# Two expert results per token: summed in DRAM by the scatters instead of on VectorE after a load

## The chip, the cores and the metric
The kernel runs on one core of a Trainium2 chip. The metric is the device time of one execution in microseconds (us). TensorE (PE) multiplies matrices, VectorE (DVE), ScalarE (ACT) and GpSimd (POOL) work on tiles of 128 partitions, and SyncE (SP) only issues transfers (DMAs). The profile calls the queues of transfer issues SPq, ACTq and POOLq.

## The reference
16 x 512 = 8192 tokens of width 256 go through an attention block with a layer norm before and after it, then through a mixture of 8 experts of which each token takes 2:

```python
x = x + _layernorm(_L0_attn_ref(_layernorm(x, axis=-1), ...), axis=-1)
x = x + _layernorm(_L0_ffn_ref(_layernorm(x, axis=-1), ...), axis=-1)
...
weights_BSK, indices_BSK = jax.lax.top_k(probs_BSE, TOP_K)
norm_weights_BSK = jax.nn.softmax(weights_BSK, axis=-1)
...
fuse_BSEF = act_BSEF * up_BSEF
down_BSED = jnp.einsum('BSEF,EFD->BSED', fuse_BSEF, kernel_down_EFD)
out_BSD = jnp.einsum('BSED,BSE->BSD', down_BSED, full_weights_BSE)
```

The second line is what the change is about: the weighted results of a token's two experts are added, normed, and added to x (called x2 in the kernel: the residual).

## The kernel before
It has five stages, each a block at whose end the engines meet.

1. `prepare_weights` (to about 29 us) turns and splits the attention weights, builds constants, clears the zero rows of `xn2_d`, and fills `table_d`, the list from which the experts read their tokens, with filler entries. An entry is a row of four numbers: the token, its weight, and the row to which the result goes. Fillers point at a zero row and at dump rows.
2. `attention` (to about 1420 us) runs a software pipeline over 16 blocks of 512 tokens. One iteration of the loop does different steps of several blocks. SyncE's queue carries the trips of q and k through DRAM (`write_qk`, `stack`) and the trip of the row maxima (`max_rows`: `a_mt` to `mt_d`, wait, `mt_d` to `q_st`), on which the second score product (`stp`, L686) waits. GpSimd's queue loads x and y and stores y, x2 and xn2. At the end of an iteration it enters the tokens of an older block into `table_d` by eight indirect transfers (L510). The destination row, in `W["where"]`, is k x T + token for the k-th expert of a token, so that the two results of a token go to two rows of `pair_d`.
3. `route` (to about 1474 us) loads and splits the expert weights and works out which tile belongs to which expert.
4. `experts` (to about 2098 us) runs 72 tiles of 256 entries. For a tile, SyncE loads its entries (`e_pair`), GpSimd gathers the tokens (`e_xg`, L1227, two transfers of 128 rows), TensorE projects (`ps_g`, `ps_u`), ScalarE and VectorE make `e_h`, TensorE projects down (`ps_y`), ScalarE weights (`e_yw`, L1338, two halves), and GpSimd scatters (L1235, two transfers of 128 rows of 1 KB to `pair_d`). GpSimd's order is: gather for the tile three ahead, then scatter of this tile. After the first eight entry loads SyncE loads the first 12 blocks of x2 into SBUF (`x2_ahead`, L1215, in the profile `x_ahead<-x_d`).
5. `finish` (L1382) goes over 16 blocks of 512 tokens with three sets of buffers (D = 3). SyncE loads both expert results of a block (L1412) and, from block 12 on, its x2 (L1416). VectorE adds the results into `f_s` (L1461), takes statistics (L1464, L1467) and, one block behind, makes the shift `f_nb` (L1454). GpSimd makes `f_rs` from the variance: epsilon (L1425), power (L1427), scale (L1429); and one block behind it adds the residual (L1441) over all 1024 columns. ScalarE norms (L1481) in place and issues the store of the block before (L1476). The order on each engine is that of the code; nothing reorders it.

Of the kernel before, what the change touches and what calls it, by code (L numbers as in the profile page):

```python
# [43 lines left out]
def clears(T):  # L44

    return 1 + -(-(E * region(T) // P) // (5 * P))


def prepare_weights(nc, W, x, w_qkv, b_qkv, w_out, b_out, gamma, beta, xn2_d, table_d, cleared):


    with ExitStack() as ctx:
# [32 lines left out]
        zeros = sb("zeros", [P, 512], F16)  # L85
        filler = sb("filler", [P, 5, P, 4], I32)
        dest_base, dest_first = sb("dest_base", [P, 1], I32), sb("dest_first", [P, 1])
# [4 lines left out]
        with nc.Block() as block:  # L92
            @block.sync
            def _(sp):
# [20 lines left out]
                sp.dma_start(xn2_d[T:, :], zeros[:]).then_inc(cleared, 16)  # L115
                table = table_d.rearrange("(p r) c -> p (r c)", p=P)
                sp.wait_ge(filler_step, 13)
# [6 lines left out]
            def _(pool):  # L124
# [9 lines left out]
                nc.gpsimd.iota(dest_base[:], pattern=[[0, 1]], base=0, channel_multiplier=1).then_inc(filler_step, 1)  # L134
                pool.wait_ge(filler_step, 8)
# [69 lines left out]
            def _(dve):  # L205
# [3 lines left out]
                dve.wait_ge(filler_step, 8)  # L209
                nc.vector.tensor_scalar(filler[:, :, :, 2], filler[:, :, :, 2], DUMP - 1, None, ALU.bitwise_and).then_inc(filler_step, 1)  # L210
                nc.vector.tensor_scalar(dest_base[:], dest_base[:], 4, None, ALU.arith_shift_right).then_inc(filler_step, 1)
                dve.wait_ge(filler_step, 10)
                nc.vector.tensor_copy(dest_first[:], dest_base[:]).then_inc(filler_step, 1)
                dve.wait_ge(filler_step, 11)
                nc.vector.tensor_scalar(dest_first[:], dest_first[:], float(DUMP), float(KE * T), ALU.mult, ALU.add).then_inc(filler_step, 1)
                dve.wait_ge(filler_step, 12)
                nc.vector.tensor_scalar(filler[:, :, :, 2], filler[:, :, :, 2], dest_first[:], None, ALU.add).then_inc(filler_step, 1)
# [65 lines left out]
def attention(nc, W, x, y_d, x2_d, xn2_d, table_d, qk_d, mt_d, router, w_src, w_max, cleared):  # L283
# [6 lines left out]
    with ExitStack() as ctx:  # L290
# [53 lines left out]
        wr_in = sem("wr_in")  # L344
# [60 lines left out]
        with nc.Block() as block:  # L405
            @block.sync
            def _(sp):
# [34 lines left out]
                def body(b):  # L442
# [527 lines left out]
def shared(nc, ctx):  # L970

    def sb(name, shape, dt=F32):
# [9 lines left out]
        "xa": sb("xa", [P, 4, 256]), "x_first": ctx.enter_context(nc.semaphore("x_first")),  # L982
# [14 lines left out]
DUMP = 2048  # L997
# [151 lines left out]
def experts(nc, R, table_d, xn2_d, pair_d, x2_d, T):  # L1149
# [6 lines left out]
    with ExitStack() as ctx:  # L1156
# [46 lines left out]
        with nc.Block() as block:  # L1203
# [16 lines left out]
            def _(pool):  # L1220
# [156 lines left out]
def ahead(T):  # L1377

    return min(T // 512, 12)


def finish(nc, R, pair_d, x2_d, out, T):  # L1382


    N, D = T // 512, 3
    with ExitStack() as ctx:
# [6 lines left out]
        acc, xs = sb("acc", [P, D, KE, 4, 256]), sb("xs", [P, D, 4, 256])  # L1393
        s, o = sb("s", [P, D, 4, 256]), sb("o", [P, D, 4, 256])
        raw, st, rs = sb("raw", [P, D, 4, 6]), sb("st", [P, D, 4, 2]), sb("rs", [P, D, 4])
        nb = sb("nb", [P, D, 4])
        acc_in, xs_in = [sem(f"acc_in{k}") for k in range(D)], [sem(f"xs_in{k}") for k in range(D)]
        out_done = [sem(f"out_done{k}") for k in range(D)]
        added, bn, agg, rstd, shift = sem("added"), sem("bn"), sem("agg"), sem("rstd"), sem("shift")
        normed, summed = sem("normed"), sem("summed")  # L1400

        def rows(dram, i):
            return dram[i * 512:(i + 1) * 512, :].rearrange("(t p) h -> p t h", p=P)

        with nc.Block() as block:  # L1405
            @block.sync
            def _(sp):
                for i in range(N):
                    if i >= D:
                        sp.wait_ge(added, i - D + 1)  # L1410
                    for k in range(KE):
                        sp.dma_start(acc[:, i % D, k], rows(pair_d[k * T:(k + 1) * T, :], i)).then_inc(acc_in[i % D], 16)  # L1412
                    if i >= ahead(T):
                        if i >= D:
                            sp.wait_ge(summed, i - D + 1)
                        sp.dma_start(xs[:, i % D], rows(x2_d, i)).then_inc(xs_in[i % D], 16)  # L1416

            @block.gpsimd
            def _(pool):
# [11 lines left out]
                def total(i):  # L1431
                    pool.wait_ge(normed, 4 * (i + 1))
                    if i < ahead(T):
                        pool.wait_ge(R["x2_ahead_in"], 16 * ahead(T))  # L1434
                        x2 = R["x2_ahead"][:, i]
                    else:
# [121 lines left out]
```

## Time and profile before

| | us |
|---|---|
| median of 3 runs | 2199.22 |
| lowest, highest | 2194.36, 2201.82 |
| profiled execution | 2194.53 |
| its span | 2192.6 |

The three runs bracket the profiled execution, which is 4.7 us below their median. The profile's page gives busy times over the span: PE 1765.3 us (81%), DVE 1375.5 (63%), ACT 1122.0 (51%), POOL 798.0 (36%). These are means over stages with different limits, so the rows further down are taken by stage. The times in the rows are in us from the span's start unless marked ns. Releasers, where a row names one, are inferred from semaphore events.

### The profile page before, as it was taken

How to read it: one execution, taken by the hardware profiler on the slowest of the kernel's cores; microseconds unless marked ns; L12 is line 12 of the kernel's file. 1: busy time of each engine (PE TensorE's matmuls, PEld its weight loads, DVE VectorE, ACT ScalarE, POOL GpSimd, SP SyncE). 2: the span in 40 equal slices, each digit the busy share in tenths (PEclk: the TensorE clock that was granted, in tenths of full speed). 3: DMA queues.
4: the chain of work that ended last, by engine and by line, in shares of the span. 5: the costliest groups of instructions: out<-in, count | busy, mean ns of one | idle time of the engine just before them, and what ended most of it. 6: DMA issues, size and time to landing. Idle time of an engine off the chain costs nothing. (4 is left out here: it accounts for less than half of the span.)

```text
span 2192.6 us, 41874 instructions
## 1 busy us (share of the span) xinstructions
PE 1765.3 (81%) x12055; PEld 1117.5 (51%) x12055; DVE 1375.5 (63%) x2854; ACT 1122.0 (51%) x1954; POOL 798.0 (36%) x1108
## 2 busy tenths in 40 slices
PE   2678888998998999898999896009999999999900
PEld 1333344444444444444444444008999999999800
DVE  5577988888788888878888873172333333333366
ACT  1145565656656665665665562054555555555523
POOL 3000121333332342333343144604444444444368
PEclk9588899989889998989998995559999999999955
DMA  5446445454534545444453521075222222222177
GB/s 164 112 123 188 146 119 145 104 151 112 140 98 123 148 100 133 131 110 128 112 153 90 135 63 48 11 230 175 65 64 70 62 67 65 64 69 63 57 249 258
DMA packets 156690, 254.70 MB, mean 116 GB/s; under 512 B 44816, under 2 KB 89744, under 8 KB 156432
## 3 DMA queue, kind: packets, MB, share of 16 engines
q1 hardware_dynamic: 107936, 144.15, 25.3%
q0 software_dynamic: 31600, 87.85, 13.2%
q10 hardware_dynamic: 17024, 20.97, 3.0%
q8 instruction: 81, 1.33, 0.3%
q14 instruction: 49, 0.40, 0.1%
HBM read 147.37 MB, written 105.51 MB: 115 GB/s over the span
## 5 line engine op out<-in xcount | busy, mean ns | idle before, releaser
L778 ACT ACTIVATE a_probs<-stp 128x512 f32<-128x512 f32 x1024 | 573.0, 598 | 509.4 <-PE stp L686 504.2
L958 DVE TENSOR_REDUCE a_mx<-sm 128x1 f32<-128x512 f32 x1024 | 679.7, 682 | 210.6 <-PE sm L678 208.6
L678 PE MATMUL sm<-k_st,q_st 48*128 48x512 f32 x1024 | 476.9, 520 | 110.5 <-DVE a_mx L958 75.6
L686 PE MATMUL stp<-q_st,k_st 50*128 50x512 f32 x1024 | 463.8, 517 | 23.3 <-DMA q_st<-mt_d 20.8
L678 PEld LDWEIGHTS sm<-k_st,q_st 48*128 48x128 f32 x1024 | 190.2, 206 | 479.2 <-DVE a_mx L958 292.1
L1362 DVE SCALAR_TENSOR_TENSOR e_h<-ps_u,u_scale,e_sg 128x512 f32<-128x512 f32 x144 | 108.1, 750 | 330.3 <-PE ps_u L1273 330.3
L656 PE MATMUL cacc<-a_probs,v_aug 128*32 128x512 f32 x2048 | 309.6, 680 | 1.3 <-ACT a_probs L778 1.2
L1235 POOL DMA_INDIRECT pair_d<-e_yw,e_pair x144 | 141.9, 985 | 285.7 <-ACT e_yw L1338 260.3
L686 PEld LDWEIGHTS stp<-q_st,k_st 50*128 50x128 f32 x1024 | 184.3, 203 | 41.7 <-issue 19.0
L1227 POOL DMA_INDIRECT e_xg<-xn_d,e_pair x144 | 139.3, 968 | 96.7 <-DMA e_pair<-table_d 53.1
L469 POOL TENSOR_SCALAR a_rs<-a_st 128x4 f32<-128x4 f32 x48 | 11.0, 229 | 420.2 <-DVE a_st L795 420.2
L1271 PE MATMUL ps_g<-e_x_t,we_hi 128*128 128x256 f16 x576 | 157.6, 274 | 1.2 <-ACT e_x_t L1322 1.2
L1273 PE MATMUL ps_g<-e_x_t,we_lo 128*128 128x256 f16 x576 | 157.6, 274 | 0.0
L1272 PE MATMUL ps_g<-e_x_t,we_hi 128*128 128x256 f16 x576 | 157.6, 274 | 0.0
L1284 PE MATMUL ps_y<-we_hi,e_h_t 128*128 x576 | 157.0, 273 | 0.7 <-DVE e_h_t L1367 0.7
L1271 PE MATMUL ps_u<-e_x_t,we_hi 128*128 128x256 f16 x576 | 157.4, 273 | 0.0
L1272 PE MATMUL ps_u<-e_x_t,we_hi 128*128 128x256 f16 x576 | 157.3, 273 | 0.0
L1273 PE MATMUL ps_u<-e_x_t,we_lo 128*128 128x256 f16 x576 | 157.3, 273 | 0.0
L1285 PE MATMUL ps_y<-we_hi,e_h_t 128*128 x576 | 157.0, 273 | 0.0
L1286 PE MATMUL ps_y<-we_lo,e_h_t 128*128 x576 | 157.0, 273 | 0.0
L510 POOL DMA_INDIRECT table_d<-pay,a_row_i x128 | 126.5, 988 | 47.7 <-issue 34.1
L1367 DVE TENSOR_TENSOR e_h_t<-e_h,e_h_t 128x1024 f16<-128x1024 f32 x72 | 88.2, 1225 | 80.9 <-ACT e_h_t L1332 80.9
(216 smaller groups left out, 3211.5 us busy)
## 6 DMA issues: line engine op xcount, KB each, us to landing
qk_d<-a_qk_hi SPq DMA_DIRECT2D x256, 128.0 KB, 2.4
q_st<-qk_d SPq DMA_DIRECT2D x128, 192.0 KB, 3.4
k_st<-qk_d SPq DMA_DIRECT2D x128, 192.0 KB, 4.2
qk_d<-a_qk_lo SPq DMA_DIRECT2D x128, 128.0 KB, 3.9
f_acc<-pair_d SPq DMA_DIRECT2D x32, 512.0 KB, 6.3
y_d<-a_y POOLq DMA_DIRECT2D x16, 512.0 KB, 4.7
a_xp<-in_L_attn_hidden_states POOLq DMA_DIRECT2D x16, 512.0 KB, 8.0
a_yp<-y_d POOLq DMA_DIRECT2D x16, 512.0 KB, 9.0
```

The lines of the kernel that those rows point to most:

```text
L656: last = te.matmul(cacc[32 * h:32 * h + 32, :], v_aug[:, jq, HG * gq + h, :], probs[:, jq % 2, h, :], start=(jq == 0), stop=(jq == 3), ski ...
L678: te.matmul(sm[r % 2][:], q_st[at:at + KR, ga, slot, t * P:(t + 1) * P], k_st[at:at + KR, ga, slot, :], start=True, stop=True).then_inc(sm ...
L686: te.matmul(stp[r % 2][:], k_st[at:at + KM, g, r // 2, j * P:(j + 1) * P], q_st[at:at + KM, g, r // 2, :], start=True, stop=True).then_inc ...
L778: sc.activation(probs[:, j % 2, r, :], stp[r % 2][:], ACT.Exp, scale=HD ** -0.5).then_inc(exp_done, 1)
L958: ve.reduce_max(mx[:, ga % 2, row:row + 1], sm[r % 2][:], AX_X).then_inc(max_done[r % 2], 1)
L1235: pool.indirect_dma_start(pair_d, bass.IndirectOffsetOnAxis(ap=pair[:, k, s, 2:3], axis=0), yw[:, k % 4, s, :], None).then_inc(stored[k % ...
L1271: te.matmul(out, weight("hi", e, at, P), x_hi, start=(c == 0), stop=False)
L1272: te.matmul(out, weight("hi", e, at, P), x_lo, start=False, stop=False)
L1273: last = te.matmul(out, weight("lo", e, at, P), x_hi, start=False, stop=(c == 1))
L1284: te.matmul(out, hh_, weight("hi", e, at, 256), start=(c == 0), stop=False)
L1285: te.matmul(out, hl_, weight("hi", e, at, 256), start=False, stop=False)
L1286: last = te.matmul(out, hh_, weight("lo", e, at, 256), start=False, stop=(c == 3))
```

## The change
The two results of a token are added in DRAM. `sum_d` has one row per token and 256 dump rows; it replaces `pair_d` with two rows per token and 8 x 2048 dump rows. In parts:

- Zero rows. The preparation clears the dump rows; the attention stage clears 512 token rows per iteration, from SyncE, after the last `max_rows` of the iteration's body. `zeros` moves to the shared tensors, since attention reads it. The fillers' destination becomes T or-ed with the low 8 bits of the entry's number, which takes away a small GpSimd operation and three small VectorE operations net.
- Destinations. Both experts of a token have the token as their destination row.
- Scatters. They accumulate (`compute_op=ALU.add`). Before its first scatter a tile waits until both scatters of the tile before have landed, as the two experts of a token may be in neighbouring tiles.
- `finish`. One load per block in place of two, four sets of buffers in place of three, all 16 blocks of x2 loaded ahead in the expert stage (four more loads). The statistics read the load directly; the add L1461 is gone. The norm reads `f_acc` and writes `f_s`. The residual add is two blocks behind, and is split: VectorE adds the first two of a block's four columns groups, GpSimd the last two, 512 columns each. The store waits for both and is two blocks behind.

```diff
-                    for c in range(2):
-                        step(nc.gpsimd.iota(iota_i[:, 0:4], pattern=[[P, 4]], base=c * k * T - 512, channel_multiplier=1))
+                        step(nc.gpsimd.iota(iota_i[:, 0:4], pattern=[[P, 4]], base=-512, channel_multiplier=1))
...
+                    if there(b, 0):
+                        zero_rows = W["zeros"][:].bitcast(F32).unsqueeze(1).to_broadcast([P, 4, 256])
+                        sp.dma_start(sum_d[bass.ts(b, 512), :].rearrange("(t p) h -> p t h", p=P), zero_rows).then_inc(sum_zero, 16)
                 iterations(sp, body)
+                sp.wait_ge(sum_zero, 16 * B)
...
                 def scatter(i, k, o):
 
+                    if there(i, -1):
+                        before = (k - 1) % U
+                        pool.wait_ge(stored[before % 4], 16 * SUB * (2 * (o if k >= 1 else o - 1) + before // 4 + 1))
                     for s in range(SUB):
                         pool.wait_ge(yw_done, SUB * i + s + 1)
                         carry(pool, passed)
-                        pool.indirect_dma_start(pair_d, bass.IndirectOffsetOnAxis(ap=pair[:, k, s, 2:3], axis=0),
-                                                yw[:, k % 4, s, :], None).then_inc(stored[k % 4], 16)
+                        pool.indirect_dma_start(sum_d, bass.IndirectOffsetOnAxis(ap=pair[:, k, s, 2:3], axis=0),
+                                                yw[:, k % 4, s, :], None, compute_op=ALU.add).then_inc(stored[k % 4], 16)
...
-    return min(T // 512, 12)
+    return T // 512
...
-    N, D = T // 512, 3
+    N, D = T // 512, 4
+    HALVES = (slice(0, 2), slice(2, 4))
...
+        def total(eng, ops, i, h):
+
+            eng.wait_ge(normed, 4 * (i + 1))
+            eng.wait_ge(R["x2_ahead_in"], 16 * ahead(T))
+            if i >= D:
+                eng.wait_ge(out_done[i % D], 16 * (i // D))
+            t = HALVES[h]
+            ops.tensor_tensor(o[:, i % D, t], s[:, i % D, t], R["x2_ahead"][:, i, t], ALU.add).then_inc(summed[h], 1)
...
                     if i >= D:
-                        sp.wait_ge(added, i - D + 1)
-                    for k in range(KE):
-                        sp.dma_start(acc[:, i % D, k], rows(pair_d[k * T:(k + 1) * T, :], i)).then_inc(acc_in[i % D], 16)
-                    if i >= ahead(T):
-                        if i >= D:
-                            sp.wait_ge(summed, i - D + 1)
-                        sp.dma_start(xs[:, i % D], rows(x2_d, i)).then_inc(xs_in[i % D], 16)
+                        sp.wait_ge(normed, 4 * (i - D + 1))
+                    sp.dma_start(acc[:, i % D], rows(sum_d, i)).then_inc(acc_in[i % D], 16)
...
                 for i in range(N):
                     rstd_of(i)
-                    if i >= 1:
-                        total(i - 1)
-                total(N - 1)
+                    if i >= 2:
+                        total(pool, nc.gpsimd, i - 2, 1)
+                for i in range(max(N - 2, 0), N):
+                    total(pool, nc.gpsimd, i, 1)
...
+                for i in range(N):
+                    stats(i)
                     if i >= 1:
                         shifts(i - 1)
+                    if i >= 2:
+                        total(dve, nc.vector, i - 2, 0)
                 shifts(N - 1)
+                for i in range(max(N - 2, 0), N):
+                    total(dve, nc.vector, i, 0)
```

What this makes of the order in the last stage: on VectorE two blocks of the steady state stood as follows before (`f_acc` is the load, `f_s` the sum, `f_raw` and `f_st` the statistics, `f_nb` the shift).

```order
L1461 TENSOR_TENSOR f_s<-f_acc 128x1024
L1464 BN_STATS f_raw<-f_s 128x6 x4
L1467 BN_AGGR f_st<-f_raw 128x2 x4
L1454 SCALAR_TENSOR_TENSOR f_nb<-f_st,f_rs 128x4
L1461 TENSOR_TENSOR f_s<-f_acc 128x1024
```

With the change, from the third block on:

```order
L1447 BN_STATS f_raw<-f_acc 128x6 x4
L1450 BN_AGGR f_st<-f_raw 128x2 x4
L1457 SCALAR_TENSOR_TENSOR f_nb<-f_st,f_rs 128x4
L1410 TENSOR_TENSOR f_o<-f_s,x2_ahead 128x512
L1447 BN_STATS f_raw<-f_acc 128x6 x4
```

The add of two results at the head of a block is gone, and half of a residual add (L1410) stands at its end. GpSimd in the same place, before:

```order
L1425 TENSOR_SCALAR f_rs<-f_st,y_scale2 128x4
L1427 TENSOR_TENSOR f_rs<-f_rs,neg_half 128x4
L1429 TENSOR_SCALAR f_rs<-f_rs,y_scale 128x4
L1441 TENSOR_TENSOR f_o<-f_s,x2_ahead 128x1024
L1425 TENSOR_SCALAR f_rs<-f_st,y_scale2 128x4
```

and with the change:

```order
L1427 TENSOR_SCALAR f_rs<-f_st,y_scale2 128x4
L1429 TENSOR_TENSOR f_rs<-f_rs,neg_half 128x4
L1431 TENSOR_SCALAR f_rs<-f_rs,y_scale 128x4
L1410 TENSOR_TENSOR f_o<-f_s,x2_ahead 128x512
L1427 TENSOR_SCALAR f_rs<-f_st,y_scale2 128x4
```

The four steps keep their order; the last has half of the columns and belongs to the block two back.

SyncE's queue around the zero store of the attention stage (`a_mt` to `mt_d` to `q_st` is the trip of the row maxima), with the change:

```order
L422 DMA q_st<-qk_d 48x1024 x2
L422 DMA k_st<-qk_d 48x1024 x2
L428 DMA mt_d<-a_mt 16x2x128
L431 DMA q_st<-mt_d 2x1024 x2
L456 DMA sum_d<-zeros 128x4x256
L428 DMA mt_d<-a_mt 16x2x128
L431 DMA q_st<-mt_d 2x1024 x2
```

Only the row L456 is new there; before, the two trips of maxima followed each other directly.

## Rows read from the trace of the kernel before

**Rows 1.** Busy time by stage: PE, PEld, DVE, ACT, POOL; clock, DMA share, GB/s
```profile
1500.00:2070.00 570.00, 570.00 (x5494) 514.11 (x5492) 187.34 (x206) 294.61 (x413) 267.81 (x274) 1.00 0.24 69
2070.00:2192.00 122.00, 14.72 (x134) 12.72 (x131) 74.36 (x165) 39.76 (x75) 80.85 (x70) 0.58 0.70 231
```

**Rows 2.** Timeline (start, duration), last stage, GpSimd: one block
```profile
2129.43 0.27 POOL L1425 TENSOR_SCALAR f_rs<-f_st,y_scale 128x4 f32<-128x4 f32 x1
2129.78 1.89 POOL L1427 TENSOR_TENSOR f_rs<-f_rs,neg_half 128x4 f32<-128x4 f32 x1
2131.77 0.30 POOL L1429 TENSOR_SCALAR f_rs<-f_rs,y_scale 128x4 f32<-128x4 f32 x1
2132.03 2.34 POOL L1441 TENSOR_TENSOR f_o<-f_s,x_ahead 128x1024 f32<-128x1024 f32 x1
```

**Rows 3.** Timeline, last stage, VectorE beside that block
```profile
2129.55 1.22 DVE L1461 TENSOR_TENSOR f_s<-f_acc 128x1024 f32<-128x1024 f32 x1
2130.81 1.40 DVE L1464 BATCH_NORM_STATS2 f_raw<-f_s 128x6 f32<-128x256 f32 x4
2132.41 1.98 DVE L1454 SCALAR_TENSOR_TENSOR f_nb<-f_st,f_rs 128x4 f32<-128x4 f32 x1
```

**Rows 4.** Timeline, start of the last stage
```profile
2098.11 18.89 SPq L1412 DMA_DIRECT2D f_acc<-pair_d  x14
2103.46 1.22 DVE L1461 TENSOR_TENSOR f_s<-f_acc 128x1024 f32<-128x1024 f32 x1 [21.02 <-DMA f_acc<-pair_d]
...
2107.92 1.04 POOL L1427 TENSOR_TENSOR f_rs<-f_rs,neg_half 128x4 f32<-128x4 f32 x1
...
2109.41 0.16 DVE L1454 SCALAR_TENSOR_TENSOR f_nb<-f_st,f_rs 128x4 f32<-128x4 f32 x1
...
2109.61 2.08 ACT L1481 ACTIVATE f_s<-f_s,f_nb,f_rs 128x256 f32<-128x256 f32 x4 [23.35 <-DVE f_nb L1454]
```

**Rows 5.** Timeline, later and last part of the last stage
```profile
2159.03 0.38 SPq L1416 DMA_DIRECT2D f_xs<-x_d  x1
...
2159.45 1.20 SPq L1412 DMA_DIRECT2D f_acc<-pair_d  x2
...
2167.75 1.81 DVE L1461 TENSOR_TENSOR f_s<-f_acc 128x1024 f32<-128x1024 f32 x1 [3.80 <-DMA f_acc<-pair_d]
...
2184.60 4.64 POOL L1441 TENSOR_TENSOR f_o<-f_s,f_xs 128x1024 f32<-128x1024 f32 x2 [0.44 <-ACT f_s L1481]
```

**Rows 6.** Transfers: rate in 40 slices of 2098 to 2193; issues, us to landing
```profile
GB/s 73 376 349 348 349 348 347 349 369 368 374 354 344 328 274 339 319 339 295 350 311 348 253 3 224 0 163 385 370 373 385 351 358 285 330 105 210 48 232 161
...
f_acc<-pair_d SPq DMA_DIRECT2D x32, 512.0 KB, 6.3
...
out<-f_o ACTq DMA_DIRECT2D x16, 512.0 KB, 4.5
...
xa<-in_L_attn_hidden_states SPq DMA_DIRECT2D x1, 512.0 KB, 3.7
```

**Rows 7.** Timeline, end of the expert stage, GpSimd's scatters; then their landings and the gathers'
```profile
2083.23 0.96 POOL L1235 DMA_INDIRECT pair_d<-e_yw,e_pair  x1 [5.63 <-ACT e_yw L1338]
2084.49 0.96 POOL L1235 DMA_INDIRECT pair_d<-e_yw,e_pair  x1 [0.30 <-issue]
...
2086.68 0.96 POOL L1235 DMA_INDIRECT pair_d<-e_yw,e_pair  x1 [1.23 <-ACT e_yw L1338]
...
DMA to landing us min/median/max: 2.4/2.4/4.7
...
DMA to landing us min/median/max: 2.6/2.8/6.7
```

**Rows 8.** Attention stage: SyncE's queue; what L686 waited for (us, times)
```profile
724.55 0.53 SPq L439 DMA_DIRECT2D q_st<-mt_d  x2
737.53 0.32 SPq L436 DMA_DIRECT2D mt_d<-a_mt  x1
...
  DMA q_st<-mt_d: 31.4, 25
```

More of the change, by code:

```diff
@@ L996 @@
 TE = SUB * P
-DUMP = 2048
+DUMP = 256
 def tiles_of(T):
@@ L1391, in sem @@
             return ctx.enter_context(nc.semaphore("f_" + name))
-        acc, xs = sb("acc", [P, D, KE, 4, 256]), sb("xs", [P, D, 4, 256])
-        s, o = sb("s", [P, D, 4, 256]), sb("o", [P, D, 4, 256])
+        acc, s, o = (sb(n, [P, D, 4, 256]) for n in ("acc", "s", "o"))
         raw, st, rs = sb("raw", [P, D, 4, 6]), sb("st", [P, D, 4, 2]), sb("rs", [P, D, 4])
         nb = sb("nb", [P, D, 4])
[L1397 to L1400, printed above, removed]
+        acc_in, out_done = [sem(f"acc_in{k}") for k in range(D)], [sem(f"out_done{k}") for k in range(D)]
+        bn, agg, rstd, shift = sem("bn"), sem("agg"), sem("rstd"), sem("shift")
+        normed, summed = sem("normed"), [sem(f"summed{h}") for h in range(2)]
         def rows(dram, i):
             return dram[i * 512:(i + 1) * 512, :].rearrange("(t p) h -> p t h", p=P)
+        def total(eng, ops, i, h):
[5 more added lines that the diff above has]
+            ops.tensor_tensor(o[:, i % D, t], s[:, i % D, t], R["x2_ahead"][:, i, t], ALU.add).then_inc(summed[h], 1)
         with nc.Block() as block:
@@ L1429, in rstd_of, with stats @@
                     nc.gpsimd.tensor_scalar(r_, r_, R["y_scale"][:], None, ALU.mult).then_inc(rstd, 1)
[L1431 to L1436, printed above, removed]
-                        pool.wait_ge(xs_in[i % D], 16 * len([n for n in range(ahead(T), i + 1) if n % D == i % D]))
-                        x2 = xs[:, i % D]
-                    if i >= D:
-                        pool.wait_ge(out_done[i % D], 16 * (i // D))
-                    nc.gpsimd.tensor_tensor(o[:, i % D], s[:, i % D], x2, ALU.add).then_inc(summed, 1)
                 for i in range(N):
                     rstd_of(i)
-                    if i >= 1:
-                        total(i - 1)
-                total(N - 1)
+                    if i >= 2:
+                        total(pool, nc.gpsimd, i - 2, 1)
+                for i in range(max(N - 2, 0), N):
+                    total(pool, nc.gpsimd, i, 1)
             @block.vector
             def _(dve):
+                def stats(i):
+                    dve.wait_ge(acc_in[i % D], 16 * (i // D + 1))
+                    if i >= D:
+                        dve.wait_ge(shift, i - D + 1)
+                    for t in range(4):
+                        nc.vector.bn_stats(raw[:, i % D, t, :], acc[:, i % D, t, :]).then_inc(bn, 1)
+                    for t in range(4):
+                        dve.wait_ge(bn, 4 * i + t + 1)
+                        nc.vector.bn_aggr(st[:, i % D, t, :], raw[:, i % D, t, :]).then_inc(agg, 1)
                 def shifts(i):
                     dve.wait_ge(rstd, 3 * (i + 1))
+                    if i >= D:
+                        dve.wait_ge(normed, 4 * (i - D + 1))
                     nc.vector.scalar_tensor_tensor(out=nb[:, i % D, :], in0=st[:, i % D, :, 0], scalar=-1.0, in1=rs[:, i % D, :],
@@ L1479, in _ @@
                     act.wait_ge(shift, i + 1)
+                    if i >= D:
+                        act.wait_ge(summed[0], i - D + 1)
+                        act.wait_ge(summed[1], i - D + 1)
                     for t in range(4):
-                        nc.scalar.activation(s[:, i % D, t, :], s[:, i % D, t, :], ACT.Identity,
+                        nc.scalar.activation(s[:, i % D, t, :], acc[:, i % D, t, :], ACT.Identity,
                                              bias=nb[:, i % D, t:t + 1], scale=rs[:, i % D, t:t + 1]).then_inc(normed, 1)
-                    if i >= 1:
-                        store(i - 1)
-                store(N - 1)
+                    if i >= 2:
+                        store(i - 2)
+                for i in range(max(N - 2, 0), N):
+                    store(i)
                 for k in range(D):
```

57 lines of the change are left out of this document (20 added, 37 removed).

## Prediction
> **What bounds the kernel now.** I read the busy time by stage first. In the expert stage TensorE is busy for all of its 570 us at full clock; in the last 122 us it is nearly idle, no engine is busy for more than two thirds, and the transfers run at 231 GB/s [rows 1]. The chain of work that ended last begins in that last stage and is mostly GpSimd's: its residual add (L1441), its power (L1427), and a piece that waits for loads. So I read the last stage in order of time.
>
> There a block of 512 tokens costs GpSimd, one after the other: epsilon 0.27, power 1.89, scale 0.30, residual add 2.34: 4.9 us from 2129.43 to 2134.37, with almost no gap [rows 2]. Meanwhile VectorE adds the two expert results (1.22), takes statistics (2130.81 to 2132.41, 1.6), and issues a shift that lasts 1.98 us [rows 3]. Undisturbed, the shift takes 0.16 and the power 1.04 [rows 4]. In the steady state the shift ends as GpSimd's residual add ends (2134.39 and 2134.37), and the power that starts during VectorE's add lasts 0.85 longer. Operations with two inputs on these two engines don't run side by side: one waits out the other. ScalarE's norm takes 2.1 [rows 4] and hides.
>
> Late in the stage VectorE waits 3.80 for its loads. They come late because of SyncE's order: block 12's x2 load (2159.03) waits for a residual add, and the loads of block 13 (2159.45) stand behind it [rows 5]. Before that the transfers move about 350 GB/s [rows 6], so GpSimd's cadence and the transfers are both near their ends, and a change that speeds up one of them alone would gain little. This one removes half of the expert loads and the late x2 loads too.
>
> **The last stage.** It runs from 2098.11 [rows 4] to the span's end at 2192.6: 94.5 us. The new one, term by term:
> - Head. One 512 KB load in place of two. The first load of the kernel, alone on the queue, took 3.7 us [rows 6]; with 0.4 of issue VectorE starts 4.1 after the stage's start, where it took 5.35 (2103.46).
> - Statistics of block 0: 1.7 (the 1.6 and its start), without the add before them.
> - Blocks 1 and 2 have no residual add yet: statistics and shift, 2.0 each, 4.0.
> - 13 blocks at the steady cadence. GpSimd's 4.9 loses the 0.85 that the power waited for the removed add, and goes from 1024 to 512 columns in the residual add. The 2.34 of it, less some 0.2 that does not scale (the 0.16 of an operation on 4 columns), leave 1.27 for the half, so 1.07 goes: 3.0. But VectorE's half needs the same turn: the add of 1.22 with 0.13 fixed gives 0.68 for half of it. GpSimd, never idle, waits for it: 3.7. VectorE's own work is 1.7 + 0.16 + 0.68 = 2.5, ScalarE's 2.1 and a store, so neither is the bound. 13 x 3.7 = 48.1.
> - Tail, from the last statistics: shift 0.13, VectorE's add 0.68, epsilon, power, scale 1.7, block 13's half on GpSimd 1.27, shift 0.13, norm 2.2, both halves of block 15 1.95, 8.1; then store and end 3.4 as before (2189.24 to 2192.6) [rows 5]: 11.5.
> Sum 4.1 + 1.7 + 4.0 + 48.1 + 11.5 = 69.4: **25.1 us gained**. Bounds of the cadence: 3.0 if the halves did run side by side (9 less in all), and 4.4 if the ring of four buffers sets it. A buffer's load is issued when ScalarE has read it, 6.7 after its statistics end (0.8 in which VectorE waits for its turn, a cadence of 3.7, the norm's 2.2), and is wanted 13.0 after them (three cadences, the 0.8, and 1.1 for shift, half add and GpSimd's epsilon between): it may take 6.3. Loads in this stage took 6.3 in the middle [rows 6], but two went together at 350 GB/s; now 1.05 MB per 3.7 us is 283 GB/s. With 8.3, as from the issue at 2159.45 to the add that waited for it at 2167.75 [rows 5], the cadence would be (8.3 - 6.3) / 3 = 0.7 more, 4.4: 9 us. I take 3.7, since the stores of the same size, which went out one by one, took 4.5 [rows 6].
>
> That engines take turns is a row here, the shift's 1.98. The Trainium skill (SBUF — State Buffer, "SBUF: two separate sides") says that VectorE with two SBUF inputs and a GpSimd operation that reads SBUF hold one port pair exclusively for a whole instruction. By that rule the split of the residual add saves 0.4 per block and not 1.07, as the trace agrees; without it the stage would be 9 us shorter.
>
> **The expert stage.** Each scatter now adds, and before a tile's first scatter GpSimd waits for the previous tile's two. Behind that wait stand this tile's scatters and the gather for three tiles on; who waits for those is TensorE, with three tiles in hand. Between the issue of a tile's second scatter and the next tile's first (2083.23) GpSimd sits idle for 5.6 us, and the plain scatter lands in 2.4 [rows 7]. An adding one is in no row. It is bounded from below by 2.4, from above by a gather and a scatter in a row, 2.8 + 2.4 = 5.2. I take 3.5, since most of a 128 KB scatter's 2.4 is not moving bytes (at 350 GB/s that is 0.4), and reads can overlap. So no tile waits, except the last: its scatter starts 3.45 after that of the tile before (2083.23, 2086.68), not 570 / 72 = 7.9. Tile 70's issue ends at 2085.45; with 3.5 and 0.4 to get going, tile 71's scatter starts at 2089.4 and not 2086.68, and itself lands 1.1 later: **3.8 us lost**, 1.6 to 7.2 at the bounds. Four more x2 loads are 2 MB, 6 us at 350 GB/s [rows 6], early in the stage, beside a TensorE whose gathers run three tiles ahead: nothing; without that cover 6.
>
> The Trainium skill (Collectives: The Full Stack, "The bandwidth ceiling: the fold count and why AG ≠ RS ≠ AR") has an adding transfer limited by its two source reads, at half the rate of a copy. By that alone it is an estimate of 0.4 us more for a scatter of this size, a landing of 2.8, and a loss at the stage's end of 2.4 in place of 3.8.
>
> **The attention stage.** SyncE gets a 512 KB zero store per block, after the load of the row maxima of group 0. The gap on its queue there is from 724.55 to 737.53, 13 us [rows 8], and at 350 GB/s the store needs 1.5. TensorE waited 31.4 us in all, 25 times, for such loads [rows 8], and the store comes behind the one it waits for. I take 1 us for brushes with GpSimd's transfers; the ends are nothing and 16 x 1.5 = 24. In the preparation the clears gain one small store and lose three VectorE operations, under the weight work: nothing.
>
> **Sum.** -25.1 + 3.8 + 1.0 = -20.3. Against the profiled execution's 2194.5 that is 2174.2. The profiled execution is 4.7 below the median of 2199.2 of the three runs; 2199.2 - 20.3 is **2179 us**.
>
> **Rivals.**
> - The forecast holds within its bounds, with the ring or the turns a little off: 2168 to 2190. Chance 0.70.
> - *Each tile waits for the last one's adding scatter.* If landing takes over 5.6 us, all 71 waits cost the excess, since the chain "issue two, land, issue two" then is the tile's time. It eats the gain from 5.9 on (20.3 / 71 = 0.29) and at 8 gives 2179 + 170 = 2350: slower. For it: nothing in the trace has read and added in DRAM, and rows may be taken one after the other. Against it: two whole transfers in a row take 5.2. Chance 0.12.
> - *The ring of loads sets the last stage's cadence*, at 4.4: 2179 + 9 = 2188. For it the 3.80 wait; against it the lower rate. 0.08.
> - *The halves do run side by side* (cadence 3.0): 2170. Against it the shift's 1.98. 0.05.
> - *The zero stores lie on the row maxima's path*: up to 23 more, 2202, about no change. Against it the 13 us. 0.05.
>
> **How the numbers follow.** About 0.3%, 6.6 us, is what a measurement of this kernel can tell from no change. Faster: 0.70 + 0.08 + 0.05, less a little, 0.82. Within: 0.06. Slower: 0.12. The range 2166 to 2194 takes in the forecast's own bounds, the ring and the side-by-side case; only the serial scatters and the full price of the zero stores lie outside.
>
> **What would show it.** The last stage some 69 us long, GpSimd's epsilon every 3.7 us, power at 1.04 more often than at 1.9, no wait of VectorE for the sum's loads after the first. Adding scatters landing between 2.4 and 5.2, GpSimd still waiting for yw and not for a landing, TensorE without a wait in the expert stage. The attention stage as long as before. I am wrong if TensorE waits in the expert stage, if the loads of the sum come late, or if GpSimd's waits name the scatter.

## The result, and the profile after

| | before | changed |
|---|---|---|
| median (us) | 2197.54 (2194.36 to 2201.82, 5 runs) | 2177.07 (2170.3 to 2185.26, 5 runs) |
| profiled execution / its span (us) | 2194.5 / 2192.6 | 2170.3 / 2168.8 |
| attention: to the first load of expert weights | 1424.6 | 1425.5 |
| expert stage: from the first load of the entry table to the first load of the sum | 622.3 | 626.4 |
| last stage: from there to the end | 94.5 | 65.4 |

The ratio is 0.992 [0.9896, 0.9945]: about 20 us faster. The prediction was 2179 us. By stages the profile has -29.1 in the last (forecast -25.1), +4.1 in the experts (forecast +3.8), and between them and in attention about +1. The sum of these is -23.8, more than the timed runs show; that is taken up under the attention stage, in the section on the prediction.

The busy time by stage of the changed kernel, which answers to [rows 1] (columns as there):

```profile
1500.00:2070.00 570.00, 568.54 (x5473) 511.64 (x5472) 186.84 (x206) 293.73 (x411) 352.25 (x272) 1.00 0.44 73
2070.00:2168.80 98.80, 17.66 (x165) 15.37 (x162) 56.89 (x166) 41.46 (x77) 65.30 (x72) 0.60 0.62 181
```

In the expert stage GpSimd's busy time rose from 268 to 352 us and the transfer engines' share from 0.24 to 0.44, at nearly the same bytes (73 GB/s, was 69). TensorE, 570.00 of 570 before, now misses 1.46.

The last stage in its steady state, timeline of the changed kernel (start, duration, engine, line; in brackets the idle time ahead and what ended it), one block:

```profile
2122.73 0.78 POOL L1427 TENSOR_SCALAR f_rs<-f_st,y_scale 128x4 f32<-128x4 f32 x1
2122.80 0.60 ACT L1483 ACTIVATE f_s<-f_acc,f_nb,f_rs 128x256 f32<-128x256 f32 x1 [1.43 <-DVE f_nb L1457]
...
2123.30 1.39 DVE L1447 BATCH_NORM_STATS2 f_raw<-f_acc 128x6 f32<-128x256 f32 x4
...
2123.59 1.04 POOL L1429 TENSOR_TENSOR f_rs<-f_rs,neg_half 128x4 f32<-128x4 f32 x1
...
2124.73 0.30 POOL L1431 TENSOR_SCALAR f_rs<-f_rs,y_scale 128x4 f32<-128x4 f32 x1
...
2124.99 1.26 POOL L1410 TENSOR_TENSOR f_o<-f_s,x_ahead 128x512 f32<-128x512 f32 x1
2125.06 1.21 DVE L1457 SCALAR_TENSOR_TENSOR f_nb<-f_st,f_rs 128x4 f32<-128x4 f32 x1
2126.20 0.68 DVE L1410 TENSOR_TENSOR f_o<-f_s,x_ahead 128x512 f32<-128x512 f32 x1
2126.23 0.78 POOL L1427 TENSOR_SCALAR f_rs<-f_st,y_scale 128x4 f32<-128x4 f32 x1
```

The epsilons stand 3.50 apart (2122.73, 2126.23), and GpSimd has no gap: epsilon 0.78, power 1.04, scale 0.30, half add 1.26, and the small starts between. The shift still ends with GpSimd's add (2126.27 and 2126.25), 1.21 long instead of 1.98, and the epsilon is 0.78 instead of the 0.27 of [rows 2]: it waits 0.51 for VectorE's half. The power is at its undisturbed 1.04.

The adding scatters, the group of their line:

```profile
L1234 POOL DMA_INDIRECT sum_d<-e_yw,e_pair x144: 1557/1586/1637, 1503.4 to 2094.3; - x144
...
  ACT e_yw L1337: 168.8, 69
...
  DMA sum_d<-e_yw,e_pair: 6.5, 2
...
DMA to landing us min/median/max: 3.6/3.9/5.6
```

Counted from the start of the issue, they land in 3.9 (2.4 in [rows 7]), and GpSimd waits for a landing only twice, 6.5 us in all. Where, and what else the stage paid, its timeline shows: GpSimd early in the stage, TensorE beside it, and GpSimd at the end.

```profile
1508.52 0.97 POOL L1223 DMA_INDIRECT e_xg<-xn_d,e_pair  x1 [0.30 <-issue]
1513.08 1.62 POOL L1234 DMA_INDIRECT sum_d<-e_yw,e_pair  x1 [3.60 <-DMA sum_d<-e_yw,e_pair]
...
1514.19 0.62 PE L1256 MATMUL ps_x<-e_ident,e_xg 128*128 128x128 f16 x8 [1.23 <-DMA e_xg<-xn_d,e_pair]
...
2086.16 1.56 POOL L1234 DMA_INDIRECT sum_d<-e_yw,e_pair  x1 [4.42 <-ACT e_yw L1337]
2088.03 1.56 POOL L1234 DMA_INDIRECT sum_d<-e_yw,e_pair  x1 [0.30 <-issue]
2092.47 1.56 POOL L1234 DMA_INDIRECT sum_d<-e_yw,e_pair  x1 [2.88 <-DMA sum_d<-e_yw,e_pair]
```

The first wait falls in the burst of x2 loads (from 1510 to 1520 the transfers are busy 0.84 of the time at 212 GB/s); TensorE stands 1.23 for a gather there; all its later waits for gathers come to 0.3. The second is the last tile's, as forecast. Split at tile 70's first scatter, the stage's +4.1 are: +1.7 up to it (1477.0 to 2086.16, against 1475.8 to 2083.23), 1.2 of it TensorE's wait; +2.9 from it to tile 71's (6.31 against 3.45); +0.6 for tile 71's longer issue; and -1.1 from its second issue to the first load (9.04 against 10.17).

### The profile page after: what moved, and what is told of

Same layout as the page of the kernel before. It is cut to its first block and busy times, and to the rows that moved or that the text cites. A ratio compares the mean times of both kernels' runs of the same rounds, so it can differ in the third digit from the quotient of the medians.

```text
span 2168.8 us, 41948 instructions
## 1 busy us (share of the span) xinstructions
PE 1756.5 (81%) x12055; PEld 1110.0 (51%) x12055; DVE 1355.9 (63%) x2850; ACT 1122.2 (52%) x1954; POOL 866.2 (40%) x1107
## 5 line engine op out<-in xcount | busy, mean ns | idle before, releaser
L674 PE MATMUL sm<-k_st,q_st 48*128 48x512 f32 x1024 | 472.0, 514 | 117.7 <-DVE a_mx L954 81.4
L1234 POOL DMA_INDIRECT sum_d<-e_yw,e_pair x144 | 230.3, 1599 | 200.2 <-ACT e_yw L1337 168.8
```

Source lines behind the costliest of these rows:

```text
L674: te.matmul(sm[r % 2][:], q_st[at:at + KR, ga, slot, t * P:(t + 1) * P], k_st[at:at + KR, ga, slot, :], start=True, stop=True).then_inc(sm ...
L1234: pool.indirect_dma_start(sum_d, bass.IndirectOffsetOnAxis(ap=pair[:, k, s, 2:3], axis=0), yw[:, k % 4, s, :], None, compute_op=ALU.add).t ...
```

## Experiments

Six of the kernels below (plain scatters, both whole adds, three buffers, x2 ahead, the serial scatter) ran once. Of these only stage lengths are compared, which behind the attention stage repeat within 1.5 us.

**The addition alone.**

```diff
-                                                yw[:, k % 4, s, :], None, compute_op=ALU.add).then_inc(stored[k % 4], 16)
+                                                yw[:, k % 4, s, :], None).then_inc(stored[k % 4], 16)
```

> The changed kernel with scatters that write instead of adding; the wait for the tile before stays. It leaves the addition out, so a token's row holds one expert's result. Theory: adding costs only in the scatter itself (issue 1.59 back to 0.98 us, landing 3.9 back to 2.4) and at the stage's end, so the expert stage (first entry load to first load of the last stage, 626.4 us) becomes 622.3 + 1.6 = 624, the last stage stays 65.4. Rival: adding also slows TensorE's gathers through the busier DMA engines (share 0.43 against 0.23); then the expert stage falls to 622 or below.

Expert stage 624.6, so the addition costs 1.7 of the 4.1. The last stage is 65.4, as expected. Its timeline at the end, GpSimd:

```profile
2093.94 0.96 POOL L1234 DMA_INDIRECT sum_d<-e_yw,e_pair  x1 [5.64 <-ACT e_yw L1337]
2095.21 0.96 POOL L1234 DMA_INDIRECT sum_d<-e_yw,e_pair  x1 [0.30 <-issue]
2098.43 0.96 POOL L1234 DMA_INDIRECT sum_d<-e_yw,e_pair  x1 [2.26 <-DMA sum_d<-e_yw,e_pair]
```

With plain scatters the wait alone costs 1.04 at the end (tile 71 starts 4.49 after tile 70, was 3.45); the addition brings that to 6.31. Of these 1.8, 0.6 is tile 70's first issue, 1.56 instead of 0.96, which starts the second one later (1.87 and not 1.27 after the first); the other 1.2 lie between the second one's start and the end of the wait (4.44, was 3.22). TensorE does not wait at 1514 in this kernel: with plain scatters the burst is covered.

**How much GpSimd's share costs.** Residual add whole on GpSimd:

```diff
-    HALVES = (slice(0, 2), slice(2, 4))
+    HALVES = (slice(0, 2), slice(0, 4))
...
-                    if i >= 2:
-                        total(dve, nc.vector, i - 2, 0)
```

> The changed kernel with the residual add whole on GpSimd again (1024 columns, two blocks behind). Theory that GpSimd's chain sets the cadence: 4.9 of before less the 0.85 of the removed add, so 4.07 us per block, last stage 65.4 + 13 x 0.57 + 1 = 74. Rival that the ring of loads or the transfers set the 3.50: the cadence stays 3.5 and the stage 66.

Last stage 74.5, where 74 was expected. GpSimd's timeline:

```profile
2149.76 0.30 POOL L1431 TENSOR_SCALAR f_rs<-f_rs,y_scale 128x4 f32<-128x4 f32 x1
2150.02 2.34 POOL L1410 TENSOR_TENSOR f_o<-f_s,x_ahead 128x1024 f32<-128x1024 f32 x1
2152.34 0.27 POOL L1427 TENSOR_SCALAR f_rs<-f_st,y_scale 128x4 f32<-128x4 f32 x1
2152.69 1.04 POOL L1429 TENSOR_TENSOR f_rs<-f_rs,neg_half 128x4 f32<-128x4 f32 x1
```

The cadence is 4.08. With VectorE's add gone the epsilon is back at 0.27; the split saves 1.08 in GpSimd's add and gives 0.51 of it back, 0.57 net. From 4.9 to 4.08 is the removed add of two results.

Residual add whole on VectorE:

```diff
-    HALVES = (slice(0, 2), slice(2, 4))
+    HALVES = (slice(0, 4), slice(2, 4))
...
-                    if i >= 2:
-                        total(pool, nc.gpsimd, i - 2, 1)
```

> The changed kernel with the residual add whole on VectorE (1024 columns, two blocks behind), GpSimd only makes the scale. Theory of turns: one add of 1.22 takes the place of 0.68 and 1.26 that exclude each other; VectorE has 1.65 + 0.13 + 1.22 = 3.0 and waits for one small GpSimd operation, 3.3 per block, last stage 65.4 - 13 x 0.2 - 0.7 = 62. Rival that the halves do overlap and the split is worth its full size: VectorE's chain with waits for power and epsilon grows to 3.9 or more, last stage over 70.

Last stage 59.9, 5.5 shorter than with the split and 2 shorter than expected. VectorE's timeline:

```profile
2150.99 0.13 DVE L1453 SCALAR_TENSOR_TENSOR f_nb<-f_st,f_rs 128x4 f32<-128x4 f32 x1
2151.04 1.23 DVE L1410 TENSOR_TENSOR f_o<-f_s,x_ahead 128x1024 f32<-128x1024 f32 x1
2152.79 1.41 DVE L1443 BATCH_NORM_STATS2 f_raw<-f_acc 128x6 f32<-128x256 f32 x4 [0.52 <-DMA f_acc<-sum_d]
```

The shift is at its own 0.13 again, since no GpSimd add stands beside it, and the whole add costs VectorE 1.23 where it cost GpSimd 2.34. The adds come 3.1 apart (2122.82 to 2160.26 over 12 blocks), and three short waits for loads (1.02, 0.99, 0.52) appear, so the ring of four is now just short.

**The ring of loads.** Three buffer sets:

```diff
-    N, D = T // 512, 4
+    N, D = T // 512, 3
```

> The changed kernel with three sets of buffers in the last stage in place of four. Theory of the ring: statistics 1.65, wait for the turn 0.8, one cadence, norm 2.2, issue 0.4 and landing 4.1 make D - 1 cadences plus one: with D = 4 it asks for 9.15 / 3 = 3.05 and hides under 3.50, with D = 3 it asks for 9.15 / 2 = 4.6; last stage 65.4 + 13 x 1.1 = 80, with VectorE waiting for loads. Rival that four sets were not needed: 3.5 and 65.4 as in the changed kernel.

Last stage 72.8, not 80. VectorE now waits for its loads 13 times (41.7 us with the first one's, about 18 of them before the stage):

```profile
2149.87 1.40 DVE L1447 BATCH_NORM_STATS2 f_raw<-f_acc 128x6 f32<-128x256 f32 x4 [1.88 <-DMA f_acc<-sum_d]
...
2151.47 0.13 DVE L1457 SCALAR_TENSOR_TENSOR f_nb<-f_st,f_rs 128x4 f32<-128x4 f32 x1
...
2153.55 1.41 DVE L1447 BATCH_NORM_STATS2 f_raw<-f_acc 128x6 f32<-128x256 f32 x4 [1.33 <-DMA f_acc<-sum_d]
```

The ring is the bound with three, as the formula says, and not with four; the 14.6 that it added were too large by a factor near two (7.4 measured). When VectorE waits, the loop shortens by itself: the shift takes 0.13 and not 1.21, since GpSimd is ahead then, and the loads land in 3.8.

**x2 loads without the rest of the change.** On the kernel before:

```diff
-    return min(T // 512, 12)
+    return T // 512
```

> The kernel before with all 16 blocks of x2 loaded ahead, and nothing else. VectorE waited 29.0 - 21.0 = 8 us for late loads in its last stage. Theory that GpSimd's chain of 4.92 per block is the bound and that it ran faster where VectorE waited: the last residual add starts 15 x 4.92 after the first, at 74 against 74.6, so the last stage goes from 94.5 to 94 and the gain of the change is none of it from here. Rival that the 8 us were lost: last stage 86.5.

Last stage 90.9, between the expectation's 94 and its rival's 86.5; expert stage 622.8 (was 622.3). So the late x2 loads held 3.6 us of the gain. The 0.5 for all 16 ahead is within what the stage varies by. GpSimd runs through to the end at the old cadence of 4.93:

```profile
2174.03 2.34 POOL L1441 TENSOR_TENSOR f_o<-f_s,x_ahead 128x1024 f32<-128x1024 f32 x1
...
2178.96 2.34 POOL L1441 TENSOR_TENSOR f_o<-f_s,x_ahead 128x1024 f32<-128x1024 f32 x1
```

So with no wait for loads but two results to add, it is GpSimd's chain and its turns with VectorE that keep the stage at 91.

**Each scatter waits for the one before it.** This makes the landing a part of the tile's chain:

```diff
                         pool.wait_ge(yw_done, SUB * i + s + 1)
+                        if s:
+                            pool.wait_ge(stored[k % 4], 16 * SUB * (2 * o + k // 4) + 16 * s)
```

> The changed kernel in which a tile's second scatter also waits until its first has landed. Measured so far: issue 1.59, landing 3.9 from the start of the issue, 0.4 to get going, a tile every 8.31 us. Theory: two landings in a row are then the tile's time, 2 x (3.9 + 0.4) = 8.6, so 0.3 more for each of 71 tiles, 22 us, and the expert stage grows from 626 to about 650. Rival that waits for landings stay hidden however they stand: 626 + 2.4 at the end.

Expert stage 747.6 where 650 was expected: the first scatters of two tiles stand 10.0 us apart on average (8.3 in the changed kernel), and not 8.6. The kernel takes 2293.99. GpSimd's timeline for one tile:

```profile
1796.04 1.62 POOL L1236 DMA_INDIRECT sum_d<-e_yw,e_pair  x1 [0.30 <-issue]
1800.78 1.57 POOL L1236 DMA_INDIRECT sum_d<-e_yw,e_pair  x1 [3.12 <-issue]
1802.66 1.01 POOL L1223 DMA_INDIRECT e_xg<-xn_d,e_pair  x1 [0.30 <-issue]
1803.97 0.97 POOL L1223 DMA_INDIRECT e_xg<-xn_d,e_pair  x1 [0.30 <-issue]
1806.61 1.63 POOL L1236 DMA_INDIRECT sum_d<-e_yw,e_pair  x1 [1.67 <-ACT e_yw L1339]
```

(The 3.12 put down to issue is the wait for the landing.) From scatter to scatter 4.74, then 1.88 and the two gathers 2.6, then what is left of a wait: GpSimd's issues stand in series with the landing, which the expectation had left out. TensorE waits 58 times for a gather, 81.4 us, and its granted clock between 1510 and 2180 is 0.96, where the changed kernel has 1.00 in the stage. The rival *every tile waits for the last one's scatter* is a real mechanism, and has a price on most of the 72 tiles; with a landing of 3.9 the changed kernel stays below it: there the next tile's scatter starts 6.4 after the second one's issue began (1515.01, 1521.39) for want of ScalarE's result, and an adding scatter needs 4.7.

**The changed kernel again**, as the neighbour of other kernels on two more chips, without an edit.

> The changed kernel itself, beside the one with late zero stores. Its attention stage (to the first weight load of the next stage) took 1425.5, 1434.0, 1440.9, 1435.8 and 1435.7 us in five executions of kernels that are alike up to there, where the one profile of the kernel before has 1424.6. Theory that the zero stores cost some us there: again 1430 to 1440. Rival that the stage only scatters by itself: around 1425 is as likely.

> The changed kernel itself, for the comparison on one chip. From the timed runs so far, less the lengths of the other stages, its attention stage ends at 1434 and 1442 us on average where that of the kernel before ends at 1428 and 1430: a mean 10 us below before in the whole is what to expect if the zero stores cost 6 to 12 us, 24 if they cost nothing.

| | changed | before | ratio | attention, experts, last stage |
|---|---|---|---|---|
| second time | 2187.46 | 2197.49 | 0.9942 [0.9913, 0.9972] | 1436.8, 626.4, 65.5 |
| third time | 2175.62 | 2196.12 | 0.9914 [0.988, 0.9948] | 1428.2, 627.3, 65.4 |

The expert and last stages repeat within 1 us. Attention doesn't: 1424.6 to 1444.6 over the 14 profiles here. Two stretches show why, the changed kernel's and that of the last kernel below (columns as in [rows 1]):

```profile
700.00:900.00 200.00, 181.03 (x1026) 89.34 (x1025) 166.00 (x390) 123.33 (x237) 72.77 (x125) 0.91 0.48 122
```

```profile
700.00:900.00 200.00, 184.55 (x981) 90.06 (x981) 160.02 (x370) 116.53 (x225) 66.97 (x121) 0.84 0.46 117
```

In the same 200 us TensorE is busier and does 981 matmuls, not 1026, because the granted clock is 0.84 and not 0.91; nothing in that stretch differs between the two kernels but the zero store. In such stretches between 300 and 1300, over the 14 profiles, the granted clock lies between 0.84 and 0.95. The timed executions say the same: over the 12 of the kernel before in the second timing the granted clock of the whole execution runs from 0.864 to 0.879 and the time from 2212.6 down to 2189.6, by a straight line 13 us for each 0.01 of clock; in the third timing it is 14. A difference in attention can't be read from one profile.

**The zero stores**, behind the whole loop:

```diff
-                    if there(b, 0):
-                        zero_rows = W["zeros"][:].bitcast(F32).unsqueeze(1).to_broadcast([P, 4, 256])
-                        sp.dma_start(sum_d[bass.ts(b, 512), :].rearrange("(t p) h -> p t h", p=P), zero_rows).then_inc(sum_zero, 16)
                 iterations(sp, body)
+                zero_rows = W["zeros"][:].bitcast(F32).unsqueeze(1).to_broadcast([P, 4, 256])
+                for b in range(B):
+                    sp.dma_start(sum_d[b * 512:(b + 1) * 512, :].rearrange("(t p) h -> p t h", p=P), zero_rows).then_inc(sum_zero, 16)
```

> The changed kernel with the 16 zero stores moved behind SyncE's last work in the attention stage, at about 1307 us, where they have 110 us to land. Theory that they brush the loads on which TensorE waits: the stage becomes 5 to 10 us shorter than in the changed kernel beside it, and the waits for the row maxima fall from 36 to 50 back to 31. Rival that they cost nothing where they were: no difference beyond the scatter of the stage.

Three times as many zero bytes, the added ones into rows that nobody reads:

```diff
-                        sp.dma_start(sum_d[bass.ts(b, 512), :].rearrange("(t p) h -> p t h", p=P), zero_rows).then_inc(sum_zero, 16)
+                        for to in (sum_d, spare[0], spare[1]):
+                            sp.dma_start(to[bass.ts(b, 512), :].rearrange("(t p) h -> p t h", p=P), zero_rows).then_inc(sum_zero, 16)
```

> The changed kernel with three zero stores in place of each one in the attention stage; the two more go to spare rows that nobody reads. Theory that the stores brush the transfers on which TensorE waits, each at 6 to 12 us over 16 blocks: 12 to 24 us slower than the changed kernel beside it, all of it before the first expert weight load. Rival that 13 us of free queue hide them: 3 x 1.5 us fit there too, and nothing changes.

And held back until the row maxima of the block have landed:

```diff
+                        if there(b, 1):
+                            wait(sp, m_in[0], 32 * (b + 2))
                         sp.dma_start(sum_d[bass.ts(b, 512), :].rearrange("(t p) h -> p t h", p=P), zero_rows).then_inc(sum_zero, 16)
```

> The changed kernel in which the zero store waits until the row maxima of group 0, issued just before it, have landed (all but the last block's). Theory that the store slows that one small load: the cost of the zero stores goes, and the kernel is as fast as the one with late stores, 6 to 10 us under the changed one. Rival that it is the 16 transfer engines' time, taken from whatever else is under way (GpSimd's stores and loads of y, x and x2, and the traffic of q and k): no difference to the changed kernel.

| | median | mean | beside it, the changed kernel's mean |
|---|---|---|---|
| behind the loop | 2177.46 | 2177.8 (5 runs) | 2187.1 (8 runs) |
| three times | 2179.79 | 2180.9 (6 runs) | 2177.3 (4 runs) |
| held back | 2174.4 | 2175.7 (4 runs) | 2177.3 (4 runs) |

The first row says that the stores cost 9, the other two that they cost next to nothing: 32 more stores gave +3.6, and keeping them off the maxima's way -1.6. A single execution strays by some 5 us. So the first difference, 9.3 with a standard error of 3.3, is hardly noise, and the other two (standard errors 2.6 and 3.5) are not different from zero. The waits agree with the latter two. TensorE's wait for the reloaded maxima, one row of the changed kernel and one of the kernel with three stores:

```profile
  DMA q_st<-mt_d: 36.0, 23
```

```profile
  DMA q_st<-mt_d: 36.7, 22
```

Against [rows 8], 31.4 and 25 times, and 40.5 in the kernel before with all x2 ahead, which has no zero store. The store goes out right behind the maxima of the block, in SyncE's timeline of the changed kernel:

```profile
728.63 0.53 SPq L431 DMA_DIRECT2D q_st<-mt_d  x2
729.37 0.41 SPq L456 DMA_DIRECT2D sum_d<-zeros  x1
741.93 0.33 SPq L428 DMA_DIRECT2D mt_d<-a_mt  x1
```

It has 12.5 us before the next trip and lands in 3.9.

**A version that takes the findings together**: residual add whole on VectorE, five buffer sets, zero stores behind the loop, and no scatter of the last tile. 16384 results in tiles of 256 with a tile begun for each of 8 experts fill at most 71 tiles, so the 72nd holds only fillers, whose results go to dump rows. (Its diff also has the two edits shown above, the late zero stores and the add whole on VectorE, and the last waits for landings count one scatter pair less.)

```diff
-                    scatter(i, k, o)
+                    if i < NTL - 1:
+                        scatter(i, k, o)
...
-    N, D = T // 512, 4
-    HALVES = (slice(0, 2), slice(2, 4))
+    N, D = T // 512, 5
+    HALVES = (slice(0, 4), slice(2, 4))
```

> Four edits on the changed kernel: the zero stores late, the residual add whole on VectorE, five sets of buffers in the last stage, and no scatter for tile 71, which holds only fillers (at most 71 tiles have entries). Theory: attention 6 to 10 us less; expert stage 626.2 - 6.3 = 620, since the last wait for a landing and one landing go; last stage 59.9 - 3 = 57, since VectorE no longer waits for loads: 20 to 25 us under the changed kernel, 0.985 of the kernel before. Rival that the fifth set brings nothing, since the loads were late for the transfers' rate: last stage 60.

2164.93 (2159.95 to 2174.84, 5 runs), ratio to the kernel before 0.9853 [0.9825, 0.9881]. Expert stage 619.9: the 6.3 between the last two tiles' scatters are gone. Last stage 57.5: the adds come 2.9 apart (2125.64 to 2160.65 over 12 blocks), VectorE is hardly idle, and after the first load none is waited for, with loads that land in 5.8. The attention stage, expected 6 to 10 us shorter, is not: 1444.6 in the profile. What is left in the last stage is VectorE's own 1.40 + 0.36 + 0.13 + 1.22:

```profile
2150.16 1.40 DVE L1444 BATCH_NORM_STATS2 f_raw<-f_acc 128x6 f32<-128x256 f32 x4
2151.47 0.36 DVE L1447 BATCH_NORM_AGGREGATE f_st<-f_raw 128x2 f32<-128x6 f32 x4
2151.75 0.13 DVE L1454 SCALAR_TENSOR_TENSOR f_nb<-f_st,f_rs 128x4 f32<-128x4 f32 x1
2151.80 1.22 DVE L1411 TENSOR_TENSOR f_o<-f_s,x_ahead 128x1024 f32<-128x1024 f32 x1
2152.95 1.40 DVE L1444 BATCH_NORM_STATS2 f_raw<-f_acc 128x6 f32<-128x256 f32 x4
```

## Why the prediction held, and where it did not

The forecast was a gain of 20.3 us and the medians gained 20.5. That closeness is partly luck: two terms were off in opposite directions, the last stage's and the attention stage's.

**What bounds the last stage: right.** GpSimd's chain with the turns it takes with VectorE was the bound before, and is after. The kernel with the whole add on GpSimd and the one with the whole add on VectorE move it both ways by it (74.5 and 59.9 around 65.4).

**The last stage's size: off by 4.0 of 29.1.** The mis-sized term is the cadence, "GpSimd, never idle, waits for it: 3.7". It is 3.50: VectorE's half starts when the shift is through, and its first 0.03 lie ahead of the epsilon, and the small starts overlap it, so 0.68 costs 0.51. Over 13 blocks that is 2.6. The other 1.4 lie in head and tail: from the first load's issue to the statistics 3.87 (2103.37 to 2107.24, term 4.1), and the rest in blocks 1 and 2 and the tail. The bounds 3.0 and 4.4 held it.

That the two engines take turns is shown in three kernels: the shift lasts as long as GpSimd's add beside it, 1.21 beside 1.26, 2.28 beside 2.34, and 0.13 where there is none. Nor do the transfers set the cadence: with the whole add on VectorE more bytes per us go through, and the stage is shorter. The Trainium skill's rule (SBUF — State Buffer, "SBUF: two separate sides"), an exclusive port pair for a whole instruction, gave a net saving of 0.4 for the split. The traces agree in kind and have 0.57.

**The late x2 loads.** The prediction counted them within the cadence; the run that moves them alone gives them 3.6 of the 29.1. The other 25.5 come from the single load, the removed add and the split together.

**The ring with four buffers: right that it isn't the bound.** Its formula, asked for three buffers, said 80 and got 72.8. It left out that a VectorE that waits for loads no longer waits its turn behind GpSimd. The 80 also took 4.1 for a landing that was 3.8.

**The experts: +3.8 forecast, +4.1 measured, with parts that partly made up for each other.** "So no tile waits, except the last" held but for one tile in the burst of x2 loads. The landing, taken at 3.5 between 2.4 and 5.2, was 3.9. The working counted it from the end of tile 70's issue (2085.45), but the times to landing count from its start, which made its wait about 1 us too long; the longer issue and landing filled that up (from scatter to scatter 6.1 forecast, 6.31 measured), which is luck. And the 5.6 of idle time that it set against a landing stands only behind the last gather: in mid-stage two gathers lie in it, and what holds is the 6.4 from the second issue's start to the next tile's scatter. Three things were not in the working: the issue of an adding scatter is 1.59 and not 0.98, which added 0.6 at the last tile and as much again ahead of it; "beside a TensorE whose gathers run three tiles ahead: nothing" missed 1.2, which appears only when the x2 burst meets adding scatters (not in the kernel before with all x2 ahead, not with plain scatters); and the closing part got 1.1 shorter. The Trainium skill (Collectives: The Full Stack, "The bandwidth ceiling: the fold count and why AG ≠ RS ≠ AR") lays the half rate of large ReduceScatters to the two source reads that their add needs. The prediction carried this over to a scatter of 128 KB. The share of the transfer engines' time over the stage agrees in kind, 0.43 against 0.23 between 1510 and 2060; the landing estimated from it, 2.8, was too small by 1.1. The estimate scaled only the bytes; that the four times as many packets (last section) make up the rest is likely and not shown.

**The attention stage: the step that failed.** "I take 1 us for brushes" stands beside +0.9 in the two profiles, but the timed means say more, and one profile of this stage shows little, as the clock above tells. With the stages behind it taken as fixed (768.0 of the span before, 743.3 after, and 1.9 and 1.5 outside), attention lasts 1427.7 before and 1433.7 after in the first timing (means 2197.6 and 2178.5), and in the second and third 1430.5 and 1442.3, 1425.4 and 1432.5: +6, +12 and +7. That is the same as to say that the means gain 19, 13 and 18 where the two other stages give 25. The forecast's total came out right because the last stage gave 4 more than its term and attention took 5 to 11 more than its own: luck, not method.

The cause is open, and this is what the runs say of the two candidates. *The zero stores:* 32 more of them did not bring 12 to 24 us. By the same subtraction the two kernels with no store in the loop stand apart: the one with late stores has 1432.8, 2 above the kernel before on its chip and 9 below the changed one, but the best kernel has 1436.5 (mean 2166.7), 11 above the kernel before and 4 above the changed one on that chip. *The granted clock:* the kernel before had 0.871 on average in the second timing and 0.8735 in the third, the changed kernel 0.873 and 0.877. The shorter last stage alone lifts that mean by 0.005 ((0.42 x 122.0 - 0.40 x 98.8) / 2190, from [rows 1] and the row of the changed kernel). So the rest of the changed kernel was granted 0.003 and 0.001 less, by the 13 to 14 us per 0.01 an estimated 4 of the 12 us and 2 of the 7. Some 5 to 8 us are left that neither explains. The two profiles hid them, as the changed kernel's had the higher clock in attention (kernel before, then changed, columns as in [rows 1]):

```profile
60.00:1400.00 1340.00, 1149.76 (x6252) 566.96 (x6252) 1035.83 (x2351) 742.35 (x1416) 409.35 (x678) 0.86 0.45 119
60.00:1400.00 1340.00, 1141.72 (x6252) 560.81 (x6252) 1035.58 (x2351) 742.70 (x1416) 408.75 (x678) 0.87 0.47 125
```

**The rivals.** *Each tile waits* lost: 2 waits, not 71. An adding scatter would have had to take some 1.7 us longer (6.4 against 4.7); the serial kernel shows the price if it had come. *Halves side by side* lost by the epsilon's 0.51, and *the ring* by VectorE's waits (none after the first blocks, 22.4 us in 2 times). *Zero stores on the maxima's path*, which reached to +23, lost in that size.

## What to carry to other kernels

Two engines that take turns are one resource: count the work of both in one sum, and put an operation that both could do whole on the engine that does it faster (1.23 against 2.34 here), before splitting it. Adding in DRAM halves what is read back, and costs GpSimd 0.6 more per issue and the transfer engines at least twice their time for the scatters; it is cheap as long as neither is near its limit and the landing fits into an idle stretch that is there already. Look at the tail of such a chain for work that has no effect: the last tile's scatter was worth 6 us.

## What the runs showed of the hardware

- An indirect scatter that adds takes GpSimd 1.59 us to issue (plain 0.98 to 0.99) and lands in 3.9 (plain 2.4), for 128 rows of 1 KB.
- Its packets are small. Between 1600 and 2000, with 96 scatters and 96 or 97 gathers in each kernel (the kernel before, then the changed one), those of 512 B to 2 KB go from none to 12365, some 128 for each scatter, and those of 2 to 8 KB from 6144 to 3072, 32 fewer for each: 128 packets of 1 KB where there were 32 of 4 KB. The share of the transfer engines' time from 1510 to 2060 goes from 0.23 to 0.43, at 65 and 68 GB/s; that of GpSimd's queue, which holds gathers and scatters, from 20.1% to 39.6% between 1600 and 2000. As only the scatters changed, their own time there at least doubled.

```profile
DMA packets 22322, 26.11 MB, mean 65 GB/s; under 512 B 16128, under 2 KB 16128, under 8 KB 22272
DMA packets 31615, 26.19 MB, mean 65 GB/s; under 512 B 16128, under 2 KB 28493, under 8 KB 31565
```

- A GpSimd operation on four columns with one tensor input waits for a VectorE add as well: the epsilon, 0.27 alone, took 0.78 beside an add of 0.68, and 1.24 beside one of 1.23.
- Loads of 512 KB land in about 3.8 to 4.1 when one goes at a time (six to seven early in the stage, when four are issued together), and in 5.8 with five buffers in turn.
